# Moving the y subtractions of every image from GpSimd to VectorE, the sum-of-squares matmul one chunk earlier, and the last image's casts ahead of its rows

## The diff under test

The sum of squares of the image before is put on TensorE behind chunk 4 of `t` instead of behind chunk 5. VectorE makes the y sums of every image; before, GpSimd made them for all but the last image. In the last image the cast for stage 2 stands ahead of the first four rows, and the casts for stages 4 to 6 stand each ahead of a row instead of behind it.

```diff
@@ TensorE, a half of t
-                    if squares_bank is not None and k == 5:
+                    if squares_bank is not None and k == 4:
                         stat_squares(b - 1, squares_bank)
@@ ScalarE, body
-                if not last:
+                if last:
+                    y_split(b, 2, odd)
+                else:
                     split_x(b + 1, 0, 0)
                 if not first:
                     finish(b - 1, 0, 4)

                 t_to_u(b, 1, odd)
                 if last:
-                    y_split(b, 2, odd)
                     copy_z1(b, odd)
@@ ScalarE, body, for j in range(3, STAGES)
-                    if not (last and j == 3):
+                    if not last:
                         y_split(b, j, odd)
-                    if last:
+                    else:
+                        if j + 1 < STAGES:
+                            y_split(b, j + 1, odd)
                         finish(b - 1, j + 1, j + 2)
@@ VectorE, body
                 else:
+                    if last:
+                        for k in range(KZ):
+                            y_split(b, 2, k, odd)
                     variance(b - 1, odd)
                     scale(b - 1, 0, 2)
@@ VectorE, body, last image, behind u_to_w
-                    for k in range(KZ):
-                        y_split(b, 2, k, odd)
                     mean_sum(b)
@@ VectorE, body, other images
                     split_x(b + 1, 0, 1)
                     mean_sum(b)
+                    dve.wait_ge(w_ready, SET * (2 * b + 2))
+                    dve.wait_ge(y_lo_ready, KZ * (STAGES * b + 1))
+                    y_sum(Y11[odd], Y12, Y11[odd])
+                    dve.wait_ge(y_summed, 8 * b + 2)
+                    y_sum(YT, Y22, Y11[odd])
                     split_x(b + 1, 0, 2)
+                    dve.wait_ge(y_summed, 8 * b + 4)
+                    y_sum(Y12, Y22, Y12)
                     if not first:
                         scale(b - 1, 4, 5)
                     for k in range(KZ):
                         y_split(b, 1, k, odd)
                     split_x(b + 1, 0, 3)
                     mean_done(b, odd)
+                    dve.wait_ge(y_lo_ready, KZ * (STAGES * b + 2))
+                    y_sum(YT, Y21[odd], YT)
                     for k in range(KZ):
                         y_split(b, 2, k, odd)
                     if not first:
                         scale(b - 1, 5, MZ)
                     u_to_w(b + 1, 0, 1 - odd)
@@ GpSimd
-            def y_sums(b, odd):
...
             channel_factors(0)
-            y_sums(1, 1)
             with pool.Fori(1, NB // 2 - 1) as c:
                 channel_factors(2 * c - 1)
-                y_sums(2 * c, 0)
                 channel_factors(2 * c)
-                y_sums(2 * c + 1, 1)
             channel_factors(LAST - 2)
-            y_sums(LAST - 1, 0)
             channel_factors(LAST - 1)
```

More of the change, by code:

```diff
@@ L1345, in _ @@
                 b_sums(b)
-            def y_sum(dst, in0, in1, k):
-                nc.gpsimd.tensor_tensor(dst[:, k, :], in0[:, k, :], in1[:, k, :], ALU.subtract).then_inc(y_summed, 1)
-            def y_sums(b, odd):
[L1351 to L1366, removed]
             pool.wait_ge(consts_ready, 1)
```

## What the kernel has to compute

```python
t = einsum('oc,bchw->bohw', Wt, x); p = einsum(..., Wp, x); g = einsum(..., Wg, x)
att[o] = sum over n of  a[o] * p**o * g           # o = 0, 1, 2, one number per image
y = sum over o of  att[o] * a[o] * t**o
z = einsum('oc,bchw->bohw', Wz, y)
mu, var = mean and variance of z over (c, h, w)
out = (z - mu) * rsqrt(var + 1e-5) * gn_w + gn_b + x
```

## Baseline

| what | value |
| --- | --- |
| time, median of three | 2605.84 us (2605.53 to 2608.23) |
| the profiled execution: its time, its span | 2605.14 us, 2603.0 us |
| TensorE busy | 2553.6 us, 98% |
| VectorE, ScalarE, GpSimd busy | 1811.1, 1049.1, 632.0 us |
| GpSimd's y subtraction (L1347) | x120, 199.5 us, 1693 ns each |
| TensorE busy from 1700 to 2440 us | 731.78 of 740.00 us |
| TensorE busy from 2520 to 2560 us | 34.46 of 40.00 us |

### One profiled run, no edit

One profiled execution on the slowest core, in us unless ns is written; L12 is line 12 of the kernel. 1 busy time (PEld: TensorE's weight loads), 2 busy tenths in 40 slices (PEclk: granted clock), 3 DMA queues, 4 the chain that ended last, 5 costly groups with the idle time before them and its releaser, 6 DMA issues.

```text
span 2603.0 us, 34963 instructions
## 1 busy us (share of the span) xinstructions
PE 2553.6 (98%) x11170; PEld 2093.8 (80%) x11170; DVE 1811.1 (70%) x2781; ACT 1049.1 (40%) x1795; POOL 632.0 (24%) x420
## 2 busy tenths in 40 slices
PE   8999999999999999999999999999999999999995
PEld 6888888888888888888888888888888878888884
DVE  8877667777666777766857666676666756676667
ACT  4222222222222222223445455455545455455554
POOL 2433223334222443321102220122102221122202
PEclk9999999999999999999999999999999999999998
DMA  4211211111111111112424533355334543355344
GB/s 146 81 47 51 65 56 56 50 47 48 64 64 48 64 48 48 48 65 81 154 82 170 194 138 132 132 183 179 130 114 163 194 144 132 131 178 178 130 146 162
DMA packets 111931, 282.66 MB, mean 109 GB/s; under 512 B 7872, under 2 KB 7872, under 8 KB 111808
## 3 DMA queue, kind: packets, MB, share of 16 engines
q1 hardware_dynamic: 94528, 218.13, 25.4%
q10 hardware_dynamic: 17280, 62.92, 6.0%
HBM read 213.92 MB, written 67.11 MB: 108 GB/s over the span
## 4 chain that ended last, share of the span: by engine, by line
PE 85%; DVE 6%; ACT 4%; issue 2%; ACTq 1%; POOL 1%; DMA 0%; SPq 0%; DVEq 0%; POOLq 0%
PE bank_a L391 15%; PE bank_a L393 14%; PE bank_a L392 14%; PE bank_b L391 14%; PE bank_b L393 14%; PE bank_b L392 14%; ACT fin L740 2%; DVE fin L1140 2%; DVE x_lo L1001 1%; ACTq L742 1%; ACT x_hi L665 1%; DVE split_b L869 1%; DVE flat_t L887 1%; DVE split_a L856 1%; ACT y_raw L682 0%
## 5 line engine op out<-in xcount | busy, mean ns | idle before, releaser
L869 DVE TENSOR_TENSOR split_b<-flat_t,split_b 128x512 fp32r<-128x512 f32 x448 | 407.6, 917 | 331.5 <-ACT split_b L588 331.3
L588 ACT CAST split_b<-flat_t 128x512 fp32r<-128x512 f32 x448 | 279.1, 623 | 863.6 <-PE bank_b L393 424.1
L1319 POOL TENSOR_TENSOR flat_t<-flat_t 128x512 f32<-128x512 f32 x248 | 402.8, 1645 | 779.4 <-DVE split_b L869 742.9
L391 PE MATMUL bank_a<-split_b,split_a 128*128 128x512 f32 x768 | 300.8, 392 | 6.4 <-DVE split_b L869 5.7
L391 PE MATMUL bank_b<-split_b,split_a 128*128 128x512 f32 x768 | 300.9, 392 | 2.6 <-DVE split_a L856 2.1
L392 PE MATMUL bank_b<-split_b,split_a 128*128 128x512 f32 x768 | 299.6, 390 | 0.0
L392 PE MATMUL bank_a<-split_b,split_a 128*128 128x512 f32 x768 | 299.6, 390 | 0.0
L393 PE MATMUL bank_b<-split_b,split_a 128*128 128x512 f32 x768 | 299.4, 390 | 0.0
L393 PE MATMUL bank_a<-split_b,split_a 128*128 128x512 f32 x768 | 299.3, 390 | 0.0
L1001 DVE TENSOR_TENSOR x_lo<-x_raw,x_hi 128x1024 fp32r<-128x1024 f32 x128 | 178.3, 1393 | 150.5 <-ACT x_hi L665 150.3
L1347 POOL TENSOR_TENSOR y_raw<-y_raw 128x512 f32<-128x512 f32 x120 | 199.5, 1693 | 311.2 <-DVE y_raw L1009 248.5
(11 more groups left out here) (143 smaller groups left out, 5013.2 us busy)
## 6 DMA issues: line engine op xcount, KB each, us to landing
x_raw<-in_x_dram SPq DMA_DIRECT2D x132, 512.0 KB, 4.0
flat_t<-in_x_dram SPq DMA_DIRECT2D x61, 1024.0 KB, 4.9
fin<-in_x_dram SPq DMA_DIRECT2D x120, 512.0 KB, 4.9
out_dram<-fin ACTq DMA_DIRECT2D x116, 512.0 KB, 3.0
flat_t<-in_x_dram SPq DMA_DIRECT2D x4, 512.0 KB, 9.0
flat_t<-in_wpg_t_dram SPq DMA_DIRECT2D x4, 512.0 KB, 9.8
z_sb<-in_wt_t_dram SPq DMA_DIRECT2D x4, 512.0 KB, 5.0
z_sb<-in_wz_t_dram SPq DMA_DIRECT2D x4, 512.0 KB, 6.6
```

The costliest lines, as they stand in the source:

```text
L391: nc.tensor.matmul(bank, hi_w, hi_x, start=first, stop=False, skip_group_check=resumed)
L588: nc.scalar.copy(b_hi[:, k, :], flat_t[:, 4 * B_FROM[j] + k, :]).then_inc(b_hi_ready, 1)
L869: nc.vector.tensor_tensor(b_lo[:, k, :], flat_t[:, 4 * B_FROM[j] + k, :], b_hi[:, k, :].bitcast(FP32), ALU.subtract).then_inc(b_lo_ready, 1)
L1319: nc.gpsimd.tensor_tensor(d, i0, i1, op).then_inc(b_summed, 1)
```

## Expected

The prediction took TensorE to bound the kernel: 2605.8 us less 2 us in the middle images and 8 us in the last image gave 2595.8, stated as 2596 us, with 2589 to 2603 holding it 8 times in 10.

## Timing with the edit

New time over old: 0.9884, so faster.

The changed kernel takes 2575.97 us (median; 2574.82 to 2577.57) against 2605.78 us: a ratio of 0.9884, 95% interval 0.9867 to 0.9901, or 30 us less.

The account below looks back on a forecast made before the run.

Parts of the forecast that it names:

- What it brings is earlier rows, off the path in the middle images.: Middle images: the squares matmul one chunk earlier brings earlier rows, claimed to be off the path there.
- The wait of about 0.8 us hangs on the last three rows.: TensorE's wait for VectorE's products, each image: the last three rows gate it; it stays or shrinks by some 0.2 us.
- Its size, 0.8 us per image.: TensorE's waits on VectorE's products over the second half: 6.5 + 4.8 us, once per image, about 0.8 us each.
- The y sums on VectorE cost about what the lost contention gives back, worth 0 to 4 us.: Each image: subtractions add about 5.2 us to VectorE, rows scale faster without GpSimd; 0 to 4 us gained over 14 images.
- The squares cost TensorE nothing.: Squares matmul one chunk earlier: no cost to TensorE, since VectorE sat 3.17 us waiting for it and its operand was ready.
- The last image, 8 us.: Last image: casts ahead of rows remove most of 7.8 us of waits on GpSimd's low parts, clock partly returns; 8 us.
- ScalarE's ten squares behind the last row: End of the last image: ScalarE still has these to do, so not all of the gain there reaches the end.

## Afterwards

### Why the prediction was wrong

The main cause of the 30 us is the sum-of-squares matmul one chunk earlier. With it alone the kernel took 2583.2 us against 2608.0; with the whole change but that one line it took 2593.0 us against 2607.1, and with the last image's casts alone 2597.0 us against 2608.0. The prediction (2596 us, range 2589 to 2603, against 2576 measured) had the direction and the last image about right and missed the middle images.

- *"What it brings is earlier rows, off the path in the middle images."* This step, which put the worth of the earlier squares at nothing, failed. The four rows that those squares release stand on ScalarE ahead of the step that turns image b's second half of t into y (L682). That step feeds VectorE's products, and TensorE's next group waits for the first product to free its bank: 0.9 to 1.2 us in almost every image, 13.6 us in all at this point, and 6.3 us more at other points of the middle images, 4.0 of them on a late low part six chunks on. All of it, 20 us, went with the one line alone. Moving just two of the four rows behind that step, squares untouched, brought 21 us: it was the rows.
- *The wait of about 0.8 us hangs on the last three rows.* It was put at the wrong place. Two groups of products per image free a bank; the prediction took the wait to stand at the second group, behind the last three rows, where the y subtractions come between. The lines of the waits view give no place. TensorE's timeline does: in the image near 1950 us of the kernel before, the first matmul on x, into bank_b, starts at 1955.28 us, 1.18 us late. That is the first group, behind the first four rows. In stages 1 to 6 of z, one of which waits for the second group, TensorE lost under 0.2 us over all middle images together.
- *Its size, 0.8 us per image.* Too small: the record of a matmul lasts 0.39 us and undisturbed ones start 0.2266 us apart, so the profile's idle time leaves out the first 0.16 us of each stall, and small stalls entirely. By start-to-start times the middle images lost 20 us, not the 11.3 us of the waits view.
- *The y sums on VectorE cost about what the lost contention gives back, worth 0 to 4 us.* Right in size when done alone (4.1 us: 2603.9 against 2608.0), but by luck: the wait that was to shrink grew a little (the waits for products from 11.3 to 12.0 us), and what went is 4.0 us of stalls on the late low part, which the prediction does not name. With the squares earlier there is nothing left for it to win: the change without this move took 2575.5 us (0.9879 of the kernel before), with it 2576.0 (0.9884).
- *The squares cost TensorE nothing.* Right: the operand was long ready, and VectorE still waits 0.43 us for the matmul.
- *The last image, 8 us.* Somewhat low. By start-to-start times its waits and slowed matmuls fell from 15.0 us to nothing, and 4.7 us came back ahead of the last matmul: 10.3 us net. Of the 4.7 us, 3.0 are, as forecast, ScalarE's ten squares behind the last row; for the other 1.7 us VectorE read its last banks later behind TensorE's last product than before. In the kernel after VectorE stood still 3.81 us for the squares, 0.79 us before:

```profile
2557.05 0.17 DVE L1104 TENSOR_REDUCE st<-square_part 128x1 f32<-128x17 f32 x1 [3.81 <-ACT squared L730]
```

The gains of the parts alone (24.8, 4.1 and 11 us) add up to more than the whole, mostly since the squares alone already take what the y sums would, and the squares and the casts both take the first wait of the last image, 2.6 us. Without the squares' line the rest of the change brought 14.1 us, 4 more than the 10 us that the prediction counted for it; the line itself, counted at nothing, is the larger part of the miss.

### What to carry to other kernels

Before calling work off the path, look at what stands behind it in program order on its own engine: a row that is late itself harms nobody, but the step behind it did. Place each repeated wait of the bottleneck in its timeline (which operand, which bank) before naming its cause, and judge a pipelined engine by how many instructions it starts in a stretch, not by its busy share. A change of several parts is worth taking apart: here one character brought most of the gain, and the largest part of the diff nothing that can be measured.

### What the runs showed of the hardware that was not expected

A long wait can cost TensorE twice. In the kernel before, last image:

```profile
2540.16 0.50 PE L391 MATMUL bank_a<-y_hi,wz_split 128*128 128x512 f32 x1 [2.45 <-DVE y_lo L1018]
...
2556.52 0.39 PE L393 MATMUL bank_b<-y_hi,wz_split 128*128 128x512 f32 x1
2560.79 0.80 PE L391 MATMUL bank_a<-y_hi,wz_split 128*128 128x512 f32 x1 [3.88 <-POOL y_lo L1385]
2561.38 0.63 PE L392 MATMUL bank_a<-y_lo,wz_split 128*128 128x512 f32 x1
2561.81 0.63 PE L393 MATMUL bank_a<-y_hi,wz_split 128*128 128x512 f32 x1
```

Behind the wait of 3.88 us the matmuls start 0.43 us apart instead of 0.2266, until 2565.65: some 2.4 us more on top of the wait. The granted clock there was 0.50, the lower of its two levels (1.2 GHz; 2.4 GHz ahead of the wait). Behind the second such wait, 3.87 us, the matmuls first went on at nearly the full pace, from 2578.20, and slowed only at 2579.46, which cost some 1.6 us. Behind the wait of 2.45 us they went on at the full pace. With the casts ahead both waits and both slow stretches are gone.

The releaser in brackets can mislead. In the kernel before, L682 was listed as waiting 0.96 us for a matmul on bank_a, which it does not read; in the kernel after, the same 0.96 us is listed for the row ahead of it, and in both L682 starts 0.80 to 0.81 us behind the start of that row's store.
